# Spherical-harmonic convolution block: forward pole spectra held on chip, inverse spectra turned from latitude to wave through memory

## What was changed

- The forward spectra of all samples stay in one on-chip region, `spec`: partitions 0 to 63 hold one part (r = 0) and 64 to 127 the other, with 64 channels each for e = 0 and e = 1. The stores to `spec_x` and the loads from it are gone. The centring matmul of a chunk is now four matmuls over 64 partitions, which read `spec` in place, against a centring matrix in halves.
- There are four weight buffers, not three. Weights come in four pieces (`LANES`); the first four chunks are issued piece by piece as forward work of the last two samples frees the memory under them. The order of the chunks is reversed.
- The stores of products and the loads for the first sample are issued by ScalarE in the middle stage; the products of four chunks at a time are loaded when stored. Three of the first sample's four inverse slices stand ahead of the last product.
- In the inverse, the operands of the degree-to-latitude matmuls are swapped, so latitudes come out on the partitions; the 32 transposes a sample and the four copies behind them are gone. `store_slice` writes four slices a sample to memory (2 MB), and `load_waves` reads them back with waves on the partitions, in 512-byte rows. They are issued between the output stores, up to a sample ahead.

```diff
@@ -27,23 +27,30 @@
+SLOT_OF = [j % 4 for j in range(CHUNKS - 1)] + [0]
...
+LANES = ((0, 9), (9, 17), (17, 25), (25, TERMS))
...
-SLICES = 2 * (CHUNKS // 4)
+SLICES = CHUNKS // 4
...
+WAVES_AT = (0, 1, 2, 4)
...
@@ -54,37 +61,39 @@
-        x_spec = region_s[:, 0:CHUNKS * 4 * TERMS].rearrange("p (j a s t) -> p j a s t", j=CHUNKS, a=2, s=2)
+        spec = region_s[:, :].rearrange("p (j e b t) -> p j e b t", j=CHUNKS, e=2, b=B)
...
-              for region, at in ((region_x, 0), (region_x, WEIGHTS), (region_u, 0))]
+              for region, at in ((region_x, 0), (region_u, 0), (region_x, WEIGHTS), (region_u, WEIGHTS))]
...
+        z_lat = region_u[:, 0:LAT * COMP].rearrange("p (k c) -> p k c", c=C)
...
@@ -233,6 +241,11 @@
             for h in range(2):
                 forward(PAIRS - 1, h, lambda d, s=B - 2 + h: s + d < B)
 
+        def poles_of(s, n):
+
+
+            return spec[:, 2 * n:2 * n + 2, :, bass.ds(s, 1), :].rearrange("p j e b t -> p j e (b t)")
+
         def poles_at(n):
...
-            def store_spectra(p, half):
-                j = slice(half * CHUNKS // 2, (half + 1) * CHUNKS // 2)
-                for done in (s_la, s_dl):
-                    sp.wait_ge(done, POLES // 2 * (2 * p + 2) + POLES // 4 * (half + 1))
-                for r in range(2):
-                    for e in range(2):
-                        sp.dma_start(spec_x[j, e:C:2, r, bass.ts(p, 2), :].rearrange("j c s t -> c j (s t)"),
-                                     x_spec[64 * r:64 * r + 64, j, e, :, :].rearrange("p j s t -> p j (s t)"))\
-                            .then_inc(s_xo, 16)
 
...
-            def load_weights(j, s, mixed):
+                for h in range(2):
+                    load_sample(2 * p + 2 + h, h, False)
+
+
+            def load_weights(j, mixed=None):
                 if mixed is not None:
-                    sp.wait_ge(s_mix, mixed)
-                sp.dma_start(wt[s], w_spec[j, :, :, :, :]).then_inc(s_wl[s], 16)
-
-            def load_spectra(j, e, first):
-                if not first:
-                    sp.wait_ge(s_xs, j - 1)
-                sp.dma_start(xm[e], spec_x[j, :, :, :, :].rearrange("c r s t -> c r (s t)")).then_inc(s_xm[e], 16)
-
-            def store_chunk(j, e):
-                sp.wait_ge(s_ya, j + 1)
-                sp.wait_ge(s_yd, j + 1)
-                for q in range(4):
-                    nblk = (TERMS - q + 3) // 4
-                    sp.dma_start(spec_y[:, j, q:TERMS:4, :],
-                                 ys[e][32 * q:32 * q + 16, 0:nblk * C].rearrange("p (t o) -> p t o", o=C))\
-                        .then_inc(s_yo[e], 16)
+                    sp.wait_ge(s_mix, mixed + 1)
+                for t0, t1 in LANES:
+                    sp.dma_start(wt[SLOT_OF[j]][:, t0:t1, :, :], w_spec[j, :, t0:t1, :, :])\
+                        .then_inc(s_wl[SLOT_OF[j]], 16)
 
             def load_products(b, j0, j1, done):
                 for r in range(2):
                     sp.dma_start(yt[64 * r:64 * r + TERMS, j0:j1, :],
...
+            def load_lane(j, q):
+                t0, t1 = LANES[q]
+                if j == 2:
+                    sp.wait_ge(s_tr, (B - 1) * BATCHES + batches_under(t1))
+                else:
+                    sp.wait_ge(s_dft, (B - 2 + j // 2) * WAVES + waves_under(t1))
+                sp.dma_start(wt[SLOT_OF[j]][:, t0:t1, :, :], w_spec[j, :, t0:t1, :, :])\
+                    .then_inc(s_wl[SLOT_OF[j]], 16)
+
+            for q in range(4):
+                first_lane(q)
+            for j, q in ((1, 0), (1, 1), (2, 0), (1, 2), (2, 1), (1, 3), (2, 2), (2, 3)):
+                load_lane(j, q)
+            for q in range(4):
+                load_lane(3, q)
+            for j in range(4, CHUNKS - 1):
+                load_weights(j, j - 4)
+            load_weights(CHUNKS - 1, CHUNKS - 4)
             for k in range(LOADS):
                 sp.dma_start(xb[:, k * LOAD:(k + 1) * LOAD], xv[0, :, k * LOAD:(k + 1) * LOAD]).then_inc(s_xb[k], 16)
-            for j in range(3):
...
+            z_mem = spec_x.rearrange("j c r b t -> (j c r b t)")[0:LAT * COMP * C]
+
+            def store_slice(b, i):
+                sp.wait_ge(s_zd, SLICES * b + i + 1)
+                for a in range(2):
+                    sp.dma_start(z_mem.rearrange("(h a w) -> h a w", h=LAT, a=2)[:, a, 8 * i * C:(8 * i + 8) * C],
+                                 z_lat[a * LAT:(a + 1) * LAT, 8 * i:8 * i + 8, :].rearrange("p k c -> p (k c)"))\
+                        .then_inc(s_zs, 16)
+
+            def load_waves(b, k):
+                if k == 0:
+                    sp.wait_ge(s_zs, 32 * SLICES * (b + 1))
+                elif k > 1 and not (isinstance(b, int) and b == 0):
+                    sp.wait_ge(s_y, b * STEPS + 2 * k + 2 - STEPS)
+                sp.dma_start(z_t[:, 8 * k * C:(8 * k + 8) * C].rearrange("w (n c) -> w n c", c=C),
+                             z_mem.rearrange("(n w c) -> w n c", w=128, c=C)[:, 8 * k:8 * k + 8, :])\
+                    .then_inc(s_zq[k], 16)
+
...
+                    if i == 0 and x_next:
+                        store_slice(b + 1, SLICES - 1)
+                    if i in WAVES_AT and x_next:
+                        load_waves(b + 1, WAVES_AT.index(i))
+                    if i >= STEPS - SLICES + 1 and products:
+                        store_slice(b + 2, i - STEPS + SLICES - 1)
...
+            for i in range(SLICES):
+                store_slice(0, i)
+            for k in range(SLICES):
+                load_waves(0, k)
...
+            def centre(j):
+
+                if j >= 1:
                     pe.wait_ge(s_xs, j)
-                for k in range(2):
-                    ins = nc.tensor.matmul(banks(6 + k, 1)[:, 0:B * TERMS], c_center[:, :], xm[e][:, k, :],
-                                           start=True, stop=True)
+                for e in range(2):
+                    for r in range(2):
+                        rows = slice(64 * r, 64 * r + 64)
+                        ins = nc.tensor.matmul(banks(6 + r, 1)[:, 0:B * TERMS], c_halves[rows, e * C:(e + 1) * C],
...
-                else:
-                    for e in range(8):
-                        n = 8 * (i - half) + e
-                        ins = nc.tensor.transpose(banks(at, 2)[:, e * 128:(e + 1) * 128],
-                                                  z_lat[:, n * 128:(n + 1) * 128], c_ident[:, :])
-                    ins.then_inc(s_zt, 1)
...
+                    pe.wait_ge(s_xs, CHUNKS)
+                else:
+                    pe.wait_ge(s_zd, SLICES * b + i)
                 if first:
-                    at = (6, 0)[i % 2]
-                back = 2 if first else 1
-                half = SLICES // 2
-                if i == 0 and not first:
-                    pe.wait_ge(s_ztd, half * b)
-                elif half > i >= back:
-                    pe.wait_ge(s_zd, half * b + i - back + 1)
-                elif i == half:
-                    pe.wait_ge(s_zd, half * b + half)
-                elif i >= half + back:
-                    pe.wait_ge(s_ztd, half * b + i - half - back + 1)
-                if i < half:
...
@@ -661,20 +646,29 @@
             def sample(b, first, last):
                 for i in range(STEPS):
                     n = b * STEPS + i
-                    sum_y(b, i, first)
+                    if not (first and i == 0):
+                        skip_y(b, i, first)
+                    waves_y(b, i)
                     if not (first and i < 3):
                         project(n - 3, i - 3, last)
-                    if i < SLICES // 2 and not last:
-                        inverse_slice(b + 1, i, False)
+                    if 1 <= i <= SLICES and not last:
+                        inverse_slice(b + 1, i - 1, False)
                     if not (first and i < 2):
                         hidden(n - 2, i - 2, first)
                     if not (first and i < 1):
                         turn(n - 1, i - 1, first, last)
-                    if i >= SLICES // 2 and not last:
-                        inverse_slice(b + 1, i, False)
-
-            for i in range(SLICES):
+
+            pe.wait_ge(s_f1, 1)
+            centre(0)
+            for j in range(CHUNKS - 1):
+                centre(j + 1)
+                product(j)
+            pe.wait_ge(s_ip, 32)
+            for i in range(SLICES - 1):
                 inverse_slice(0, i, True)
+            product(CHUNKS - 1)
+            skip_y(0, 0, True)
+            inverse_slice(0, SLICES - 1, True)
             sample(0, True, False)
             with pe.Fori(1, B - 1) as b:
                 sample(b, False, False)
...
+            for j in range(CHUNKS):
+                copy_product(j)
+                store_chunk(j)
+                if j == 4:
+                    act.wait_ge(s_cx, 4)
+                    for r in range(2):
+                        act.dma_start(inv_p[64 * r:64 * r + TERMS, :, :], inv_legendre[r, :, :, :]).then_inc(s_ip, 16)
```

(167 more changed lines are left out.)

152 lines of the change are left out of this document (56 added, 96 removed).

## What the kernel has to compute

```python
B, WIDTH, NLAT, NLON, HIDDEN = 8, 128, 64, 128, 64      # float32, MH = MW = 32
def block(x):
    y = _ln_ch(x, ln1_g, ln1_b)                          # over the 128 channels
    xf = rfft(y, axis=-1) * (2 * pi / NLON)
    xf = einsum('bckm,mlk->bclm', xf, PCT_FWD)           # latitudes -> degrees
    w = w_spec_r + 1j * w_spec_i                         # 128 x 128 x 32 x 32 each
    yf = einsum('bihw,oihw->bohw', xf[:, :, :32, :32], w)
    yf = pad(yf, ((0, 0), (0, 0), (0, LMAX - 32), (0, MMAX - 32)))
    xk = einsum('bclm,mlk->bckm', yf, PCT)               # degrees -> latitudes
    y = irfft(xk, n=NLON, axis=-1, norm='forward')       # waves -> longitudes
    y = gelu(y + conv1x1(x, skip_w, skip_b))
    z = _ln_ch(y, ln2_g, ln2_b)
    z = conv1x1(gelu(conv1x1(z, fc1_w, fc1_b)), fc2_w, fc2_b)
    return gelu(y + z)
out = x + block(group_norm(x, 32))                       # x: 8 x 128 x 64 x 128
```

## The kernel as it stood

| what | value |
|---|---|
| time, median of 3 | 959.86 us |
| time of the profiled execution | 964.53 us |
| its span | 962.7 us |
| TensorE matmul busy | 818.9 us (85%) |
| TensorE weight load busy (overlaps matmul) | 606.4 us (63%) |
| VectorE busy | 573.6 us (60%) |
| ScalarE busy | 506.6 us (53%) |
| GpSimd busy | 331.0 us (34%) |
| memory traffic over the span | 187.89 MB, mean 195 GB/s |

### Its profile

The page is one execution under the profiler, slowest core; times in us unless marked ns, Lnnn a source line. Parts: engine busy times, 40 slices in busy tenths (PEclk is TensorE's granted clock), DMA queues, the critical chain, the costliest instruction groups (busy, mean ns, idle before and its releaser), DMA issues.

```text
span 962.7 us, 20042 instructions
## 1 busy us (share of the span) xinstructions
PE 818.9 (85%) x7510; PEld 606.4 (63%) x7510; DVE 573.6 (60%) x1157; ACT 506.6 (53%) x1098; POOL 331.0 (34%) x198
## 2 busy tenths in 40 slices
PE   1499999999985555565769999999999999999993
PEld 1499999999983444444556566666656566666551
DVE  5987778876302233333356766677676667767553
ACT  0788889988840111111214555564555646555653
POOL 1233321333000000000003555555655555565665
PEclk9689999999996777777779999999999999999997
DMA  9543533915958889999820535444453534444332
GB/s 370 214 144 133 166 142 139 210 66 51 374 190 309 325 309 399 399 392 399 270 48 2 178 130 198 147 149 162 153 174 132 197 141 151 167 153 150 141 125 109
DMA packets 63875, 187.89 MB, mean 195 GB/s; under 512 B 21276, under 2 KB 43292, under 8 KB 53532
## 3 DMA queue, kind: packets, MB, share of 16 engines
q1 hardware_dynamic: 63838, 187.39, 55.7%
HBM read 145.17 MB, written 42.21 MB: 195 GB/s over the span
## 4 chain that ended last, share of the span: by engine, by line
issue 32%; PE 19%; POOL 17%; ACT 12%; DMA 12%; DVE 6%; SPq 2%; POOLq 0%; ACTq 0%; DVEq 0%
POOL region_x L408 15%; DMA region_s<-spec_x 10%; ACT region_u L702 7%; PE ps L479 6%; ACT region_d L710 5%; PE ps L535 4%; PE ps L441 3%; PE ps L462 2%; DVE gn_st L841 2%; PE ps L547 2%; POOL l_r L400 2%; SPq L293 1%; DVE region_l L964 1%; DVE ln_st L875 1%; DMA region_x<-in_x 1%
## 5 line engine op out<-in xcount | busy, mean ns | idle before, releaser
L400 POOL TENSOR_TENSOR l_r<-l_w,minus_half 128x8 f32<-128x8 f32 x64 | 105.4, 1647 | 459.3 <-DVE l_w L1008 459.2
L702 ACT ACTIVATE region_u<-ps,ln_r 128x128 f32<-128x128 f32 x512 | 168.3, 496 | 11.0 <-DVE ln_r L889 11.0
L408 POOL TENSOR_TENSOR region_x<-region_x,region_u 128x1024 f32<-128x1024 f32 x64 | 151.5, 2367 | 6.5 <-ACT region_x L792 6.5
L993 DVE TENSOR_TENSOR region_x<-ps,region_x 128x1024 f32<-128x1024 f32 x64 | 78.4, 1225 | 115.4 <-PE ps L657 115.4
L386 POOL TENSOR_SCALAR region_x<-region_x,gn_ab 128x1024 f32<-128x1024 f32 x64 | 75.8, 1212 | 162.2 <-DVE gn_ab L868 162.2
L462 PE MATMUL ps<-c_dft,region_u 128*128 128x128 f32 x1024 | 126.3, 280 | 1.2 <-ACT region_u L702 0.9
L778 ACT ACTIVATE region_x<-l_r 128x512 f32<-128x512 f32 x64 | 40.2, 629 | 162.8 <-POOL l_r L400 162.8
L462 PEld LDWEIGHTS ps<-c_dft,region_u 128*128 128x128 f32 x1024 | 121.8, 193 | 2.8 <-ACT region_d L710 1.7
L612 PE MATMUL ps<-region_u,skip_s 128*128 128x512 f32 x256 | 120.6, 594 | 2.0 <-DVE region_u L987 1.7
L754 ACT ACTIVATE region_l<-ps 16x1152 f32<-16x1152 f32 (+1 forms) x32 | 34.2, 1068 | 161.8 <-PE ps L535 161.6
L875 DVE BATCH_NORM_STATS2 ln_st<-ps 128x6 f32<-128x256 f32 x256 | 93.1, 410 | 31.0 <-PE ps L441 30.6
(11 more groups left out here) (64 smaller groups left out, 1150.9 us busy)
## 6 DMA issues: line engine op xcount, KB each, us to landing
region_x<-in_w_spec SPq DMA_DIRECT2D x14, 4224.0 KB, 15.8
region_x<-in_x SPq DMA_DIRECT2D x32, 1024.0 KB, 4.7
region_u<-in_x SPq DMA_DIRECT2D x32, 1024.0 KB, 5.4
out_dram<-region_x SPq DMA_DIRECT2D x64, 512.0 KB, 2.9
spec_x<-region_s SPq DMA_DIRECT2D x32, 132.0 KB, 4.3
region_u<-in_w_spec SPq DMA_DIRECT2D x1, 4224.0 KB, 13.4
region_s<-spec_x SPq DMA_DIRECT2D x16, 264.0 KB, 12.0
region_d<-spec_y SPq DMA_DIRECT2D x14, 264.0 KB
```

What stands on the lines that cost most here:

```text
L400: nc.gpsimd.tensor_tensor(l2_r[i % 2][:, :], l2_w[i % 2][:, :], minus_half[:, :], ALU.pow)\
L408: nc.gpsimd.tensor_tensor(ob[i % 2], r2[i % 2], xb[:, k * STEP:(k + 1) * STEP], ALU.add)\
L702: ins = nc.scalar.activation(u[h][:, :, k * BATCH + t], banks(2 * (k % REGIONS), 2)[:, t * 128:(t + 1) * 128], ACT.Copy, scale=ln_r[k % RE ...
L993: nc.vector.tensor_tensor(rr[i % 2], banks(6 if last else 2, 2), g[i % 4], ALU.add).then_inc(s_r, 1)
```

## Forecast, written ahead of the run

The prediction took the weight stream to bound the middle stage and TensorE the last. From 959.9 us it took off 40 us up to the first step's wave matmuls and 29 us in the last stage: 891 us, 8 in 10 between 876 and 908.

## On the chip

The edit saved 4.8% of the run time.

The changed kernel takes 914.22 us (median of 4, 913.09 to 915.81) against 960.24 us before (median of 4, 959.16 to 961.24): a ratio of 0.9518, with a 95% interval of 0.95 to 0.9537, so about 46 us faster. 891 us had been forecast, with a range that ended at 908.

What follows compares the result with a forecast made beforehand.

Steps and rivals of the forecast that it cites:

- direction: Whole kernel: the change makes it faster, chance 0.96; same 0.01, slower 0.03.
- both limits: Middle stage: bound by the weight stream, DMA 0.97 busy at 384 GB/s; last stage: by TensorE, busy 57 of 57 us.
- the first product near 291 us: Middle stage: with the spectra in place, the first product starts near 291 us instead of 310.71.
- the last weights near 444 us: Middle stage: 57.5 MB left to move at 384 GB/s takes 150 us, so the last weights land near 444 us.
- the traffic is free: Last stage: 4.2 MB more a sample lifts 157 GB/s to about 250, under the 384 seen; loads issued a sample ahead.
- The forecast's way to the other side: Last stage: wave loads and SyncE queue waits hold up stores and inputs 10 us a sample, ending near 965 us; slower 0.03.
- the last stage was to gain 7 x 4.15 = 29 us: Last stage: removing the transposes saves 4.15 us a sample, 29 us over seven samples, as nothing else is near its limit.
- the end of the middle stage was to take 20 us: Middle stage's end: last product, copies, memory trips and last slice add about 20 us; first wave matmuls end near 464, not 503.87.
- the 5.38 us run of transposes: First step, before its wave matmuls: a run of 24 transposes, 5.38 us, counted as part of the 40 us gained.

## Review

### Why the prediction was wrong

**The main cause of the 46 us.** Two gains. With the spectra kept on chip and four weight buffers, but the 32 transposes a sample still in place, the kernel took 933.56 us, 0.9714 of the time before: about 27.5 us. Of these, 7 to 8 us are the fourth buffer: with three, the kernel took 922.04 us instead of 914.22. The other 20 or so are nearly all the earlier start of the products, at 291.93 us instead of 310.71, as they no longer wait for the spectra to go out and back: with three buffers the stretch from the first product to the last took 160.2 us, and 161.3 before. The remaining 19 us or so, found as a difference, come from the transposes gone from the stage that TensorE bounds: a sample takes 53.25 us instead of 56.25, and with the transposes back it took 56.25 again.

**Right: direction, both limits and the earlier start.** The forecast put the weight stream as the limit of the middle stage and TensorE as that of the last. From 340 to 440 us of the changed kernel the DMA engines ran at 414 GB/s with TensorE 61.88 of 100 us busy, and in the last stage TensorE was busy 56.86 of 57 us. It put the first product near 291 us (291.93) and the last weights near 444 us; they landed at 438.3 (issued at 411.7, 26.6 us to landing), as the stream ran at 414 GB/s and not at the 384 of the kernel before, and the last product started at 441.55 behind three inverse slices. Putting that product ahead of the slices started it at 438.51 us, but the kernel took 912.81 us, not told apart from 914.22: TensorE then waited for the next sample's products, and 1.3 of the 3.0 us were left at the second step.

**Right: the traffic is free.** It said that 4.2 MB more a sample, at some 250 GB/s, would collide with nothing. 249 GB/s were measured, and without the stores and loads of the waves of samples 1 to 7 the sample stayed at 53.24 us and the kernel took 912.48 us. The forecast's way to the other side, 10 us a sample of held-up stores and inputs, didn't come; worked out, 10 us over seven samples would have given 961 us and not the 965 that it named.

**Wrong, about 11 us: the last stage was to gain 7 x 4.15 = 29 us and gained 18.** This is the term that failed most: it priced the transposes by busy time and put the waits that they covered at nothing ("nothing else is near its limit"). The 4.15 us were the busy time of 32 transposes, 1.04 us for eight. But in the kernel before eight of them held the next instruction back by 0.87 us only (719.30 to 720.17 us); the rest of their recorded time overlaps what follows. Four groups are 3.5 us. About 0.5 us of that came back at each sample's end: there the transposes had covered a wait for VectorE's scaled skip weights, which themselves wait for ScalarE, and now the skip matmul starts 1.21 us after the MLP's transposes instead of 0.88, with 0.1 us more lost in its own run and somewhat less than that in the step after. That leaves 3.0 us a sample, 21 us over seven. With the skip weights made earlier, the skip matmul came 0.92 us after those transposes and the sample fell to 52.97 us, which shows that the wait was real. And the stage starts at a granted clock of 0.50: from the end of the first step's wave matmuls to that of the second's it takes 6.81 us (470.35 to 477.16) instead of 4.26 (503.87 to 508.13), 2.5 us lost in the step's skip matmul (3.78 us against 1.98) and wave matmuls (1.84 against 1.09). 21.0 - 2.5 is 18.5; measured from the end of the first waves to the end of the span, the stage takes 440.85 us instead of 458.8, 18.0 less.

**Wrong, about 6 us: the end of the middle stage was to take 20 us from the last weights on and took 28.8 from the last product's start.** The forecast counted the 5.38 us run of transposes among what is gained there, and with 5.6 us for the product it left 14.4 us for the copies, two round trips through memory, the last slice and the first waves. That was too little; in the kernel before, with one round trip and the transposes, this stretch took 31.9 us (471.98 to 503.87). Measured, the first trip (products) takes 6.7 us (450.39 to 457.07), the second (waves) 7.6 us (460.57 to 468.20), and TensorE works at a low clock: the mean granted clock was 0.69 from 440 to 450 us, where most of the product's 6.30 us lie, and 0.50 under the slice (2.09 us) and the first waves (2.10 us, 1.12 at full clock). For the one sample where the wave turn lies on the path, memory and transposes cost the same: 28.8 us against 29.4 us with the transposes back. The 2.5 us by which the product began early made up for some of it.

**About 6 us: two executions, not two kernels.** The milestones were read from a profiled execution of 964.53 us, while the sum was taken from the median of 959.9 us, 4.6 us less; the profile after, 913.09 us, lies 1.1 us below its median. Which stage held those microseconds isn't known. Among executions profiled here with the same code up to that point, the last product started between 441.55 and 444.83 us, so what lies ahead of it alone moves by 3 us. The three parts, 11, 6.5 and 5.7 us, are the 23 us between 891 and 914.2.

**The clock at the restart.** TensorE waits from 449.8 to 457.2 us, and the granted clock of the changed kernel falls to 0.50, the 1.2 GHz level. It is still there at 475 us, and at 1.00 from 477 on. With identity transposes run in TensorE's gaps, the first waves took 1.19 us instead of 2.10, but the next skip matmul still 3.34 instead of 3.78, and the kernel took 911.55 us, not told apart from 914.22. One window of the changed kernel (length, busy us of PE, PEld, DVE, ACT, POOL, clock, DMA share, GB/s):

```profile
473.00:475.00 2.00, 2.00 (x3) 0.34 (x1) 0.00 (x0) 0.00 (x0) 0.00 (x0) 0.50 0.84 174
```

### What to carry to other kernels

In a stage that TensorE fills, price what leaves by the distance between the starts of neighbouring instructions, not by busy time, and look for waits that the departing work had covered. A turn of data through memory was free here where it could be issued a sample ahead (53.24 us a sample without it, 53.25 with it), and cost as much as the transposes where it lay on the path (28.8 against 29.4 us); there TensorE waited, and its granted clock was 0.50 afterwards. Before adding small milestones up, ask how far the profiled execution lies from the median.

### What the runs showed of the hardware

**The granted clock rose while only transposes ran.** In the kernel with 30 identity transposes ahead of the first sample's last inverse slice and 75 behind it, TensorE waited from 453.9 to 457.6 us, then ran the slice's 16 matmuls and from 459.6 us on nothing but transposes. The windows of that kernel:

```profile
457.00:460.00 3.00, 2.41 (x18) 2.22 (x19) 0.29 (x1) 0.29 (x1) 0.00 (x0) 0.50 0.01 1
460.00:463.00 3.00, 3.00 (x17) 3.00 (x16) 0.93 (x1) 0.00 (x0) 0.00 (x0) 0.52 0.57 156
463.00:466.00 3.00, 3.00 (x30) 3.00 (x29) 0.00 (x0) 0.00 (x0) 0.00 (x0) 1.00 0.68 205
...
473.00:475.00 2.00, 2.00 (x4) 0.67 (x2) 0.00 (x0) 0.00 (x0) 0.00 (x0) 0.53 1.04 251
```

The clock went from 0.50 to 1.00 while TensorE ran transposes and nothing else. The Trainium skill says otherwise of TensorE's transpose mode on the page "TensorE: Matmul & The Clock Gate", section "Part 4: PE-mode transpose", beside figures for bf16: the full clock doesn't engage for it. Whether these transposes use that mode the trace doesn't show; it records them as matmuls against the identity. For them the measurement decides: float32 transposes went at full clock, and it rose under them. What was not expected either is that it was back at 0.53 from 473 to 475 us, after waits of 0.7 and 1.2 us with only 1.2 us of wave matmuls between, so that the next skip matmul took 3.34 us.

**A small load behind a stream.** ScalarE issues the products' loads on a queue of its own. In the kernel with the identity transposes, the chain of waits still has 13.11 us for a load of 66 KB, issued while the last weights and the first sample's input, which SyncE had issued, were on their way; with that stream over, the next such load takes 1.93 us:

```profile
428.13 13.11 DMA region_p<-spec_y
...
455.53 1.93 DMA region_p<-spec_y
```

By the Trainium skill, "DMA: Bandwidth & Descriptors", section "Issuing engines are not separate DMA queues", DMAs of all issuing engines share the same DMA engines and interleave on them; the trace agrees, with 13.11 against 1.93 us.

**A small VectorE instruction whose length changed with its place.** The copy of the current scales took 0.16 us before and 0.56 us after the change, where it comes just behind a wait for ScalarE. In the kernel with the skip weights made earlier it took 0.15 us, but the multiplication ahead of it, which now reads its column from the table, took 1.02 us where it had been 0.29 us: for the samples whose column is picked by the loop counter, and also, with 1.03 us at 520.17 us, for the one whose column stands fixed in the program. Why is open; no run took either apart.
